# Early expert tiles placed anew between the last steps of the token groups, and the mirrored offsets taken by transpose

### Which function is being tuned?

```python
def _L0_attn_ref(x, W_in, b_in, W_out, b_out, decay, mix):
    shifted = jnp.pad(x, ((0, 0), (1, 0), (0, 0)))[:, :-1]
    inp = mix * x + (1.0 - mix) * shifted
    h = jax.nn.relu(jnp.einsum('bsd,ed->bse', inp, W_in) + b_in)
    # states: state = state * decay + h_t, scanned over the tokens
    return jnp.einsum('bsd,ed->bse', states, W_out) + b_out

def _L0_cond2_ref(x, s, ...):
    kx = modulated_linear(x, s, k_aff_w, k_aff_b, k_w, k_b).reshape(B, N, H, D)
    q = k = v = kx
    scores = jnp.einsum('bnhd,bnjd->bnhj', q, k) / math.sqrt(D)
    A = jax.nn.softmax(scores, axis=-1)
    out = jnp.einsum('bnhj,bnjd->bnhd', A, v).reshape(B, N, F)
    return modulated_linear(out, s, o_aff_w, o_aff_b, o_w, o_b)

def _L0_ffn_ref(x, gate_w, w1, b1, w2, b2):
    router_probs = jax.nn.softmax(x_flat @ gate_w, axis=-1)
    expert_idx = jnp.argmax(router_probs, axis=-1)
    expert_w = jnp.take_along_axis(router_probs, expert_idx[:, None], axis=1)[:, 0]
    for e in range(NUM_EXPERTS):
        h = jax.nn.gelu(x_flat @ w1[e] + b1[e], approximate=False)
        y = h @ w2[e] + b2[e]
        out = out + jnp.where(expert_idx == e, expert_w, 0.0)[:, None] * y
...
x = x + _L0_attn_ref(_L0_cond_ref(x, cond_512, ...), ...)
x = x + _L0_ffn_ref(_L0_cond2_ref(x, cond_512, ...), ...)
```

### What was edited?

The mirrored offsets of the scores (a product of the sums with a matrix of zeros and ones) become a transpose with a permutation of 128 columns instead of a product of 112. The early table is made of four groups instead of five and serves 9 tiles instead of 12; the counts after four groups are copied for it, and the scatters of these groups have a semaphore of their own. The early tiles' pieces stand at other places between the steps' work on TensorE, ScalarE and VectorE, the steps of the late table at other places between the tiles on VectorE, and the tails behind more of the tile loads on SyncE. The 30 other tiles wait for the late table.

```diff
@@ -24,7 +24,7 @@
     GT = G * L
     NG = B // G
     HALF = H // 2
-    MIR = (HALF - 1) * H
+    MIR = HALF * H
     FK = F // P
     T = B * L
     CAP = T + P
@@ -33,7 +33,7 @@
     CZ, CX, CWT, CID = 0, C, 2 * C, 2 * C + 1
     SKIP = 2 * T
 
-    EG, EARLY = 5, 12
+    EG, EARLY = 4, 9
     LATE = NS - EARLY
     assert EG * GT - NE * (P - 1) > (EARLY - 1) * P
     ZS = 188
...
@@ -311,8 +314,8 @@
                     sp.dma_start(rows_dram[bass.ds(r, P), :], tail[:, :]).then_inc(s_tails_done, 16)
 
             sp.wait_ge(s_etab_sb, 1)
-            sp.wait_ge(s_scat, 16 * EG * G)
             r = [first_row(0, u) for u in range(3)]
+            sp.wait_ge(s_scat_early, 16 * EG * G)
             for u in range(3):
                 load_z(0, u, r[u], True)
             for u in range(3):
@@ -323,27 +326,22 @@
             load_rest(1, 0, first_row(1, 0))
             load_z(2, 0, first_row(2, 0))
             load_rest(1, 1, first_row(1, 1))
-            sp.wait_ge(s_tail_row, 1)
-            tails(0)
             load_z(2, 1, first_row(2, 1))
             load_rest(1, 2, first_row(1, 2))
             load_z(2, 2, first_row(2, 2))
+            sp.wait_ge(s_tail_row, 1)
+            tails(0)
             load_rest(2, 0, first_row(2, 0))
             tails(NE // 2)
-            load_z(3, 0, first_row(3, 0))
             load_rest(2, 1, first_row(2, 1))
-            load_z(3, 1, first_row(3, 1))
-            load_rest(2, 2, first_row(2, 2))
-            load_z(3, 2, first_row(3, 2))
-            load_rest(3, 0, first_row(3, 0))
-            load_rest(3, 1, first_row(3, 1))
             sp.wait_ge(s_tab_sb, 1)
             sp.wait_ge(s_zero_done, 16)
+            r = [first_row(EARLY // 3, u) for u in range(3)]
             sp.wait_ge(s_tails_done, 16 * NE)
-            sp.wait_ge(s_scat, 16 * B)
-            load_z(4, 0, first_row(4, 0))
-            load_rest(3, 2, first_row(3, 2))
-            load_z(4, 1, first_row(4, 1))
+            sp.wait_ge(s_scat, 16 * (B - EG * G))
+            load_z(EARLY // 3, 0, r[0])
+            load_z(EARLY // 3, 1, r[1])
+            load_rest(2, 2, first_row(2, 2))
             with sp.Fori(EARLY // 3, NS // 3 - 1) as q:
                 r2 = first_row(q, 2)
                 load_z(q, 2, r2)
@@ -414,7 +412,7 @@
                 for k in range(G):
                     i = g * G + k
                     gp.indirect_dma_start(rows_dram[:, :], bass.IndirectOffsetOnAxis(ap=pos[:, i:i + 1], axis=0),
-                                          rows[:, i, :], None).then_inc(s_scat, 16)
+                                          rows[:, i, :], None).then_inc(s_scat_early if g < EG else s_scat, 16)
 
             def send(i, u, n):
                 gp.wait_ge(s_orow_sb, i + 1)
@@ -524,7 +522,7 @@
                 for k in (2 * half, 2 * half + 1):
                     st = st_sb[:, k * P:(k + 1) * P]
                     turn(ps_e[:, k, 0:HALF, :].rearrange("p o h -> p (o h)"), st)
-                    last = mm(ps_e[:, k, HALF + 1:H, :].rearrange("p o h -> p (o h)"), st, mirror[:, :], start=True, stop=True)
+                    last = mm(ps_e[:, k, HALF:H, :].rearrange("p o h -> p (o h)"), st, mirror[:, :], is_transpose=True, start=True, stop=True)
                 last.then_inc(s_score_ps, 1)
 
             def value_sums(g, k):
@@ -600,28 +598,25 @@
                 a, b, c, d, e = s, s - 1, s - 2, s - 3, s - 4
                 if 0 <= b < NG:
                     head_out(b)
-                if 0 <= e < NG:
+                if 0 <= e < NG and s != NG + 2:
                     ranks(e)
-                if s == NG + 3:
-                    up(1, 1)
-                if s == NG + 2:
-                    z_transpose(0, 2)
-                    up(0, 1)
                 if 0 <= c < NG:
                     score_sums(c, 1)
                 if 0 <= d < NG:
                     out_product(d)
-                if s == NG + 2:
-                    up(0, 2)
-                    z_transpose(1, 0)
-                    down_next(0, 0)
-                if 0 <= c < NG:
-                    score_tokens(c, 1)
                 if s == NG + 1:
                     pe.wait_ge(s_exp_ld, 48)
                     pe.wait_ge(s_diag_sb, NG)
                     pe.wait_ge(s_kext_sb, NG)
                     z_transpose(0, 0)
+                if 0 <= c < NG:
+                    score_tokens(c, 1)
+                if s == NG + 1:
+                    pe.wait_ge(s_x2_rows, NG)
+                    pe.wait_ge(s_etab_sb, 1)
+                    up(0, 0)
+                    z_transpose(0, 1)
+                    gate_and_tokens(d)
                 if 0 <= b < NG:
                     tokens_x2(b)
                     if s == 1:
@@ -635,26 +630,33 @@
                     head_product(a)
                 if s == 0:
                     keep_busy(4, 512)
-                if 0 <= d < NG:
-                    gate_and_tokens(d)
                 if s == NG + 1:
-                    pe.wait_ge(s_x2_rows, NG)
-                    up(0, 0)
-                    z_transpose(0, 1)
+                    up(0, 1)
+                    z_transpose(0, 2)
                 if s == NG + 2:
                     pe.wait_ge(s_attS_sb, NG)
                     down_next(0, 1)
                     up(1, 0)
                     z_transpose(1, 1)
                     down_next(0, 2)
+                if 0 <= d < NG and s != NG + 1:
+                    gate_and_tokens(d)
+                if s == NG + 2:
+                    up(1, 1)
+                    z_transpose(1, 2)
+                    down_next(1, 0)
                 if 0 <= b < NG:
                     tokens_keys(b)
                 if s == 1:
                     keep_busy(3, 512)
                 if 0 <= c < NG:
                     value_sums(c, 1)
-                    value_sums(c, 3)
-                    value_sums(c, 2)
+                    if s <= NG:
+                        value_sums(c, 3)
+                        value_sums(c, 2)
+                    else:
+                        value_sums(c, 2)
+                        value_sums(c, 3)
                 if a < NG:
                     head_hidden(a)
                 if s == 0:
@@ -663,11 +665,14 @@
                     score_sums(b, 0)
                 if 0 <= c < NG:
                     reciprocals(c)
+                if s == NG + 1:
+                    ranks(d)
+                    up(0, 2)
+                    z_transpose(1, 0)
+                    down_next(0, 0)
                 if 0 <= b < NG:
                     score_tokens(b, 0)
 
-            z_transpose(1, 2)
-            down_next(1, 0)
             up(1, 2)
             z_transpose(2, 0)
             down_next(1, 1)
@@ -848,12 +853,11 @@
                 if s == NG + 1:
                     act.wait_ge(s_etab_sb, 1)
                     act.wait_ge(s_exp_ld, 48)
-                    weights_in(0, 0)
-                    tokens_in(0, 0)
+                    z_copy(0, 0)
                 if s == NG + 2:
-                    gelu(0, 1)
-                    z_copy(1, 0)
                     gelu(0, 2)
+                    tokens_in(1, 0)
+                    act.preload_act_table(ACT.Exp)
                 if 0 <= b < NG:
                     x2_rows(b)
                 if 0 <= c < NG:
@@ -871,25 +875,25 @@
                     z_rows(d)
                 if s == NG + 1:
                     z_copy(0, 1)
-                    weights_in(0, 2)
-                if s == NG + 2:
-                    weights_in(1, 1)
-                    act.preload_act_table(ACT.Exp)
                 if a < NG:
                     head_mix(a)
                 if 0 <= c < NG:
                     reciprocals_out(c)
+                if s == NG + 2:
+                    z_copy(1, 1)
                 if 0 <= d < NG:
                     gate_exp(d)
                 if s >= NG + 1:
                     act.preload_act_table(ACT.Gelu)
+                if s == NG + 1:
+                    gelu(0, 0)
+                    z_copy(0, 2)
                 if 0 <= c < NG:
                     att_style(c)
                 if s == NG + 1:
-                    gelu(0, 0)
-                    tokens_in(0, 2)
+                    gelu(0, 1)
+                    weights_in(1, 0)
                 if s == NG + 2:
-                    tokens_in(1, 1)
                     gelu(1, 0)
                 if a < NG:
                     head_relu(a)
@@ -1081,7 +1085,7 @@
             def early(at, n, m=1):
                 return ps_a[:, at:at + n * m].rearrange("p (i e) -> p i e", i=n)
 
-            e_more, e_full, e_cum = early(0, NE, B), early(256, 1, NE), early(264, 1, NE)
+            e_more, e_full, e_cum = early(0, NE, EG * G), early(256, 1, NE), early(264, 1, NE)
             e_past, e_pasts = early(272, EARLY, NE), early(368, EARLY, NE)
             e_ex, e_row, e_at = early(464, 1, EARLY), early(476, 1, EARLY), early(488, 1, EARLY)
             e_prev = early(500, 1, NE)
@@ -1094,8 +1098,9 @@
 
```

(63 more changed lines are left out.)

### What did one profiled run look like?

How to read it: one execution, slowest core, us unless ns; L and a number is a source line. 1 busy time by engine, 2 the same in 40 slices (tenths; PEclk the granted TensorE clock), 3 DMA queues, 4 the chain that set the end, 5 groups by cost and what they waited for, 6 DMA issues and landing times.

```text
span 297.8 us, 6422 instructions
## 1 busy us (share of the span) xinstructions
PE 258.3 (87%) x1845; PEld 219.7 (74%) x1846; DVE 211.3 (71%) x469; ACT 185.2 (62%) x509; POOL 167.1 (56%) x121
## 2 busy tenths in 40 slices
PE   4988797999999999999999891997679999999950
PEld 4533667778778788788787781987578989999940
DVE  1531299697997997989979999736726667676640
ACT  1648247587686585875855623559536788888820
POOL 4001809539269498598695992746723445445550
PEclk9999799999999999999999997899959999999995
DMA  6941010010100200301002002213454333444300
GB/s 173 414 187 35 0 37 1 3 35 0 37 0 3 106 2 20 106 2 53 21 0 73 1 18 70 69 67 110 161 132 101 99 88 95 104 104 98 84 17 0
DMA packets 17290, 20.32 MB, mean 68 GB/s; under 512 B 2983, under 2 KB 14187, under 8 KB 17009
## 3 DMA queue, kind: packets, MB, share of 16 engines
q1 hardware_dynamic: 14256, 13.31, 16.5%
q0 software_dynamic: 2784, 6.33, 6.0%
q10 hardware_dynamic: 224, 0.37, 0.4%
HBM read 12.48 MB, written 7.97 MB: 69 GB/s over the span
## 4 chain that ended last, share of the span: by engine, by line
POOL 33%; PE 31%; issue 21%; SPq 4%; ACT 3%; DMA 3%; DVE 2%; POOLq 1%; ACTq 1%
POOL qk L390 14%; POOL av L407 10%; PE ps_e L586 7%; PE bank L575 7%; POOL expert_rows L416 6%; PE bank L453 4%; PE bank L462 3%; PE bank L586 3%; PE ps_e L575 3%; DMA zin<-expert_rows 2%; POOL qk L398 2%; SPq L311 1%; PE bank L481 1%; SPq L274 1%; DMA expert_rows<-rows,pos 1%
## 5 line engine op out<-in xcount | busy, mean ns | idle before, releaser
L390 POOL TENSOR_TENSOR qk<-kext 128x1792 f32<-128x1792 f32 x16 | 55.1, 3446 | 24.7 <-ACT kext L756 24.7
L453 PE MATMUL bank<-identg,av 128*128 128x128 f32 x512 | 61.4, 277 | 4.0 <-POOL av L407 4.0
L453 PEld LDWEIGHTS bank<-identg,av 128*128 128x128 f32 x512 | 57.7, 142 | 9.5 <-POOL av L407 5.7
L423 POOL DMA_INDIRECT out_dram<-x2s,oid x39 | 38.4, 983 | 41.6 <-DVE x2s L1162 40.4
L407 POOL TENSOR_TENSOR av<-e,kext 128x2048 f32<-128x2048 f32 x8 | 34.5, 4309 | 43.5 <-ACT e L780 43.5
L1022 DVE TENSOR_TENSOR av<-ps_e,kext 128x2048 f32<-128x2048 f32 x24 | 54.8, 2283 | 0.2 <-ACT ps_e L774 0.2
L416 POOL DMA_INDIRECT expert_rows<-rows,pos x32 | 31.1, 973 | 12.6 <-issue 8.2
L453 PEld LDWEIGHTS bank<-identg,qk 128*128 128x128 f32 x256 | 30.3, 147 | 6.1 <-issue 4.2
L453 PE MATMUL bank<-identg,qk 128*128 128x128 f32 x256 | 32.5, 283 | 0.9 <-POOL qk L390 0.9
L586 PE MATMUL ps_e<-w2s,qk 128*128 x208 | 30.1, 291 | 1.4 <-ACT qk L834 0.8
L575 PE MATMUL bank<-zt,w1t 128*128 128x128 f32 x208 | 28.5, 281 | 1.5 <-ACT zt L824 1.5
(11 more groups left out here) (165 smaller groups left out, 514.3 us busy)
## 6 DMA issues: line engine op xcount, KB each, us to landing
rest<-expert_rows SPq DMA_DIRECT2D x39, 65.0 KB, 1.9
zin<-expert_rows SPq DMA_DIRECT2D x39, 64.0 KB
w1s<-in_w_dram SPq DMA_DIRECT2D x1, 2048.0 KB, 7.8
w2s<-in_w_dram SPq DMA_DIRECT2D x1, 2048.0 KB, 12.2
x_in<-in_xT_dram SPq DMA_DIRECT2D x7, 256.0 KB, 2.8
expert_rows<-tail SPq DMA_DIRECT2D x9, 129.0 KB, 3.0
out_dram<-x2s,oid POOLq DMA_INDIRECT x39
b2s<-in_b_dram SPq DMA_DIRECT2D x1, 512.0 KB, 13.0
```

The costliest lines, as they stand in the source:

```text
L390: gp.tensor_tensor(dst, q, qo, ALU.mult).then_inc(s_qk_sb, 1)
L423: gp.indirect_dma_start(out_rows, bass.IndirectOffsetOnAxis(ap=oid[u][:, 0:1], axis=0), orow[u], None, bounds_check=T - 1, oob_is_err=Fals ...
L453: return mm(dst, src, ident, is_transpose=True, start=start, stop=stop)
```

### How fast was the old version?

| | |
|---|---|
| median of 3 runs | 297.45 us (297.03 to 298.78) |
| the profiled execution's own time | 299.51 us |
| span of its trace | 297.8 us |
| mean granted TensorE clock | 0.961 of full speed |
| TensorE matmul busy | 258.3 us (87%) |
| VectorE busy | 211.3 us (71%) |
| ScalarE busy | 185.2 us (62%) |
| GpSimd busy | 167.1 us (56%) |
| busy TensorE, VectorE, GpSimd from 105 to 130 us | 23.78, 23.18, 20.74 of 25 us |
| granted clock, 180 to 200, 200 to 220, 220 to 240, 240 to 280 us | 0.83, 0.91, 0.92, 1.00 |
| all groups' counts ready (cast to tail_row, VectorE L1122) | 209.74 us |
| a tail write from issue to landing, median | 3.0 us |
| last differences of the last group (VectorE L993), end | 184.06 us |
| its exponentials begin (ScalarE L780) | 186.72 us |
| value sums of 16 transposes at 186.31 us, and the same at 166.11 us | 3.23 us, 1.91 us |

### What was predicted before the run?

TensorE, VectorE and GpSimd nearly full in the eight group steps, then TensorE bound by transfers until the steady tiles. Tenth tile 7.0 us earlier, less about 1.1 us for the clock: 297.5 - 5.9 = 291.6 us, range 287.0 to 295.5.

### Did it help?

Faster: a run takes 1.1% less time than it did.

The changed kernel takes 295.07 us (median of 20 runs, 292.64 to 298.04) against 297.91 us before (20 runs, 296.39 to 299.95). The ratio is 0.9888, 95% interval 0.9866 to 0.991, which is 3.3 us faster; it leaves out four executions of the changed kernel (297.8 to 298.0 us) that count as slow, and with them the medians lie 2.8 us apart. The profiled execution took 295.57 us and has a span of 293.8 us.

A forecast was written before the change was run, and what follows sets the result against it.

The forecast's parts named there:

- The mirrored offsets, 1.5 us: Mirrored score product on TensorE: one pass instead of two saves 0.4 us per 20 us step; half counted over seven steps.
- The first wait, 2.6 us at the last exponentials: ScalarE stood behind the first early tile; without its wait for rows the last group's exponentials come 2.6 us earlier.
- the third gain: Sums of weighted values behind the first tile's wait, slowed to 3.23 us against 1.91, give 1.3 us.
- The last group's counts, forecast 5.4 us earlier: End of the last group's chain: counts ready at about 204.3 instead of 209.7 us.
- its strongest counter-case: Early tiles between the last group's steps delay its chain: counts stay at 209.7, tenth tile at 224, about 300 us.
- From the counts to the tenth tile, forecast 13 us: Before the tenth tile: eight tails and two loads about 8 us, landing 3.0, rows 2.0 to 3.2; rows at 217.3 to 218.5.
- The clock, forecast 1.1 us: TensorE idles before the tenth tile and then runs at the lower clock, costing about 1.1 us of the gain on balance.

The follow-up runs named there:

- the changed kernel's second trace: The changed kernel unaltered, timed and profiled once more beside later runs: 295.53 us, ratio 0.992 to the kernel before; span 294.2 us.

### Why was the prediction right in direction and range, and promised too much?

The forecast was 291.6 us, 5.9 us less, between 287.0 and 295.5, faster by over 1% with 0.78. Measured were 295.07 us against 297.91, ratio 0.9888 (0.9866 to 0.991): 3.3 us or 1.1% faster, inside the range, at its slow end. "Over 1%" was a close thing: by the medians of all executions it is 2.8 us or 1.0%, and timed again the changed kernel came to 295.53 against 297.47 us, ratio 0.992.

**The main cause.** (Traces are compared below by where the same instruction begins; "with beginnings alike" means the transpose alone against the changed kernel's second trace, which agree within 0.12 us up to 161 us of the span.) TensorE gets to the run of 30 late tiles, 72 to 75 us long, earlier, for two reasons. The mirrored offsets taken by transpose put everything from the seventh group's value product on 1.4 us earlier (162.4 to 162.5 us with the product, 161.0 to 161.1 with the transpose, in nine traces; the other two began late). The table of four groups removes the wait of 5.2 us for the first tile's rows: with the early table made of five groups again, and nothing else, that wait was back with 5.83 us, the tenth tile came at 225.36 instead of 219.27 us and the kernel took 302.5 us (ratio to the kernel before 1.0136).

What the new placement as a whole is worth is less well shown. Against the kernel with the transpose alone it brings the tenth tile from 221.37 to 219.27 us, 2.1 us, but the rest behind it is 74.9 instead of 72.6 us long, and the spans are equal (294.2, and 293.8 in the other trace, against 294.0). The times do show it: 297.21 us with the transpose alone (ratio 0.9981, 0.995 to 1.0013), 295.07 and 295.53 with both (0.9888 and 0.992, intervals that end at 0.991 and 0.9949). The trace of the transpose alone was the fastest of its twelve executions, those of the changed kernel were not, and no trace shows one of the slower executions with the transpose alone.

**The mirrored offsets, 1.5 us.** The prediction gave half of the 0.4 us saved in each 20 us step to the end. The step shrank from 19.96 to 19.79 us (the mean of five, from the second to the seventh value product) and the sum was 1.4 us. Right, for the reason given: the next piece starts 0.11 us behind a mirrored one and not 0.21. The Trainium skill, page "TensorE: Matmul & The Clock Gate", part on the PE-mode transpose, says that transposes do not count as busy for the clock gate as other matmuls do; by that rule more transposes could have lowered the clock. This trace does not bear it out: the granted clock is 1.00 in every stretch from 55 to 155 us after the change, where transposes of the value and score products alone are most of the instructions.

**The first wait, 2.6 us at the last exponentials.** They stood behind the first tile's copy on ScalarE. With beginnings alike the last exponentials moved from 183.33 to 180.42 us and the last group's value product from 183.79 to 180.89, 2.9 us. Right. The 16 value sums behind the wait take 1.91 us instead of 3.62, so the third gain came too.

**The last group's counts, forecast 5.4 us earlier.** This is the step that failed. The prediction added 1.5 us for the transpose, 2.6 for the wait and 1.3 for the slowed value sums, and carried the sum unchanged through the rest of the last group's chain. With beginnings alike the placement moved the counts by 1.3 us only (206.74 to 205.45), where the prediction had 3.9; with the transpose's 1.4 it is 2.7 instead of 5.4. The early tiles' pieces stand in front of the chain's on engines that work in order. The gate product of the last group had its input at about 195.4 us, 3 us earlier than with the transpose alone (198.45), and began at 198.33, behind a tile's first product that waited 1.59 us for ScalarE's copy and behind another's second product. The ranks had theirs at 201.7 and began at 204.22, behind a second product that waited 1.08 us for ScalarE's gelu. The lead was gone by then, and 1.4 us more (202.83 with the transpose alone). VectorE gave 2.7 us back: it takes the counts at once behind the ranks, 1.2 us after their start, where with the old placement they stood behind the fifth tile's bias and came 3.9 us after it. That leaves the 1.3 us. With the ranks alone put before that second product, the counts came 1.8 us earlier. The prediction named this delay as its strongest counter-case: it would eat all of the gain, the counts would stay and the kernel take about 300 us. The delay came, and ate the gain on TensorE; that VectorE gave part of it back was in neither account, and that the time still fell inside the range owes something to luck.

**From the counts to the tenth tile, forecast 13 us.** Measured 12.9 and 13.8 us. Eight tails, two loads, a landing and a load follow one another as forecast, and the table on VectorE is ready before them (213.08 us in the changed kernel's first trace, the tenth tile's load at 217.87). The tenth tile, forecast at 217.3 to 218.5 us, came at 219.76 and 219.27, and the kernel before stood at 224.88 in a trace that was itself 1.7 to 1.8 us late.

**The clock, forecast 1.1 us.** Right in kind, too small. Behind the wait of 2.91 us products of 1.06 us took 2.07 and 1.92, and the rest of the kernel was 74.9 us long; with seven dummy products in the gaps the rows came at the same time (219.05 against 219.27), the granted clock stayed at the higher of its two levels, and the rest was 72.6 us: 2.3 us. In the changed kernel's first trace it was 74.0, 1.4 us more than that. In the medians the seven dummies gave 1.4 us with overlapping intervals, and twelve gave nothing. The same page of the Trainium skill, part on how the clock oscillates, tells of a kernel whose matmuls start cold after each wait for a transfer. This case's traces agree for the wait of 2.91 us; the products behind the wait of 1.59 us took 1.16 us, and the granted clock stayed at 1.00 there (180 to 200 us).

**What the trace of before hid.** 1.7 to 1.8 us of its 297.8 were a low clock at the first score sums (3.60 us for sums that take 1.97), which the traces of the kernels with the same code up to there do not have, but for one. A difference of two single traces (4.0 us here) carries that.

**Open.** The transpose alone gave 0.9981 and the placement alone 1.0019, together 0.9888 and, timed again, 0.992. By the places of the same instructions in the traces the parts add; by the times they do not. The median granted clock of the executions points the same way: 0.963 with the transpose alone and 0.962 in the executions of the kernel before beside it, but 0.973 and 0.970 for the changed kernel. If TensorE worked all the time, 0.01 of the clock would be about 3 us of 295; that is an estimate and an upper bound, and it would cover the 2 us by which the times favour the new placement and the spans do not. But the clock does not order the executions of one kernel throughout: of the first twenty of the changed kernel, two with 0.975 and 0.976 took 296.1 and 296.2 us and six with 0.973 took 292.9 to 294.0. Why one of them falls into which case was not found.

### What carries over to other kernels?

Time won at one link of a dependent chain must be followed link by link through the in-order queues: what is filled into a gap stands in front of the chain's next piece, and that piece inherits every wait of the filler. Put the chain's small pieces (here a gate and a pair of rank products) before any filler that can wait: with the ranks moved so, the counts came 1.8 us earlier, though the time (294.41 us, ratio 0.9864) does not stand clear of the changed kernel's. Before a single trace's lead is explained, find the first mark at which two traces differ; where the code before it is the same, the difference is chance. And where one kernel has its slow stretch ahead of such a mark and the other behind it, the lead at the mark is not a gain: here 2.1 us at the mark were nothing in the span.

### What did the runs show of the hardware that was not expected?

- With twelve dummy products of 512 columns in TensorE's gaps, their results unread, the six runs of a kernel lay within 0.15 us of each other (295.35 to 295.5), where the same kernel without them ranged from 294.54 to 296.29. In the latter the three at 294.5 to 294.6 us had a mean granted clock of 0.979, the four slower ones 0.967 to 0.970. With seven dummies the scatter was back (293.4 to 295.1).
- A wait of 2.91 us cost 2.3 us more behind it in one trace, nearly its own length again; after a wait of 2.75 us in the other it was 1.4 us.
- A 512-column float32 product shows as two entries and takes 0.86 us; the 128-column transpose of the same type is one entry, and the next starts 0.11 us later.
- The landing of the last tail, 129 KB, ends the chain before the tenth tile. It took 2.58 to 4.24 us from trace to trace, whether it was issued early or late, and so moves the tenth tile by more than a microsecond.
